# Batch 0's projections with the high parts first, and its small work in another order

### Which function is being tuned?

```python
x = x + layernorm(attn(layernorm(x)))            # then an expert FFN block, untouched
def attn(x):                                     # per batch, 1024 tokens
    xn = layernorm(x) * ln_w + ln_b
    u, v, base = split(silu(xn @ uv_w.T + uv_b)) # 512 + 512 + 128 columns
    q, k = rope(base * gamma + beta)             # 128 wide each
    kernel = square(relu(q @ k.T / sqrt(128) + bias))   # bias = w[j - i + 127]
    out = u * (kernel @ v)                       # 512 wide
    return out @ o_w.T + o_b + x
```

### What was edited?

The first v tiles and u0-u3 are no longer built product by product. Their high x high matmuls go first, then those with the low weights or the low x, each as its operand is there; the sums have the same terms. Transposes of chunk 1 and 2 move in between these, and the warm-ups behind chunk 1 go. VectorE splits the whole v weight itself, normalises chunk 0 before the statistics of chunk 1, and splits the base weights earlier. ScalarE takes base 0 before chunk 2, whose staged copy moves to `kt`. GpSimd no longer splits half of the v weight, fills the flat ends of the bias and makes the shortcut rates behind the first k half, no longer waits for all of xn_lo, and does the shortcut additions behind both factor sets of batch 1. ScalarE's shortcut sums in stage 2 of batch 0 are spread over three score tiles, and the split of the output weights moves two tiles later. The declaration of the semaphore `first_hi` is left out here.

```diff
@@ -212,7 +212,7 @@
         chunk_tiles = ((0, 2), (2, 4), (4, 8))
         chunk_bank = ((W[0], W[1]), (W[2], W[3]), (A[0], A[1]))
         chunk_copy = ((tq[:, 0:2 * P], tq[:, 2 * P:4 * P]), (tqs[:, 0:2 * P], tqs[:, 2 * P:4 * P]),
-                      (tk[:, :], tks[:, :]))
+                      (kt[:, 0, :], kt[:, 1, :]))
 
         last_order = (0, 1, 3, 2)
 
@@ -598,9 +599,13 @@
                 nc.gpsimd.tensor_copy(row[:, high:high + NW], wrow[:, ::-1]).then_inc(row_built, 1)
                 nc.gpsimd.tensor_copy(row[:, high + NW:], wrow[:, 0:1].to_broadcast([P, EXT - high - NW])
                                       ).then_inc(row_built, 1)
+
+            def bias_flat_high():
+                nc.gpsimd.tensor_copy(bias[:, SKEW1:], wrow[:, 0:1].to_broadcast([P, BW - SKEW1])
+                                      ).then_inc(flat_built, 1)
+
+            def bias_flat_low():
                 nc.gpsimd.tensor_copy(bias[:, 0:SKEW0], wrow[:, NW - 1:NW].to_broadcast([P, SKEW0])
-                                      ).then_inc(flat_built, 1)
-                nc.gpsimd.tensor_copy(bias[:, SKEW1:], wrow[:, 0:1].to_broadcast([P, BW - SKEW1])
                                       ).then_inc(flat_built, 1)
 
             def shortcut(b):
@@ -665,14 +670,17 @@
                 rope_k_affine(0, 0)
                 q_sin(0, 0)
                 rope_k(0, 0)
+                bias_flat_high()
                 k_low(0, 0)
+                bias_flat_low()
+                first_shortcut_rates()
                 rope_k_affine(0, 1)
                 rope_k(0, 1)
                 k_low(0, 1)
+                q_sin(0, 1)
                 pool.wait_ge(ow_hi_ready, 1)
                 nc.gpsimd.tensor_tensor(ow_lo[:, :, :], ow_raw, ow_hi[:, :, :].bitcast(f32), ALU.subtract
                                         ).then_inc(ow_split, 1)
-                q_sin(0, 1)
 
             def stage1(c):
                 rope_k_affine(c, 0)
@@ -693,8 +701,8 @@
                     for h in range(NH):
                         normalise(b + 1, h)
                         normalise_once(b + 1, h)
-                        if is_first(b) and h == 0:
-                            shortcut(b)
+                    if is_first(b):
+                        shortcut(b)
                 else:
                     factors(0)
                     factors(1)
@@ -767,9 +775,6 @@
 
             first_rate(0)
             first_rate(1)
-            pool.wait_ge(uvw_v_hi, 1)
-            nc.gpsimd.tensor_tensor(uvw_lo[:, 1, E:2 * E], uvw_raw[:, 1, E:2 * E], uvw_hi[:, 1, E:2 * E].bitcast(f32),
-                                    ALU.subtract).then_inc(uvw_v_split, 1)
             bias_row()
             first_rate(2)
             pool.wait_ge(uvw_u_hi, 1)
@@ -778,10 +783,8 @@
                 es = slice(half * E // 2, (half + 1) * E // 2)
                 nc.gpsimd.tensor_tensor(uvw_lo[:, :, es], uvw_raw[:, :, es], uvw_hi[:, :, es].bitcast(f32),
                                         ALU.subtract).then_inc(uvw_u_split, 1)
-            first_shortcut_rates()
             pool.wait_ge(rope_loaded, 32)
             pool.wait_ge(col_loaded, 16)
-            pool.wait_ge(first_ready, 6)
             first_stage1()
             stage2(0, True)
             stage1(1)
@@ -849,7 +852,8 @@
                 for k in range(KH):
                     gain, shift = col[:, C_LNW + k:C_LNW + k + 1], col[:, C_LNB + k:C_LNB + k + 1]
                     src = chunk_bank[c][k][:, 0:(b - a) * P]
-                    nc.scalar.activation(xn_hi[:, k, a * P:b * P], src, ACT.Identity, bias=shift, scale=gain)
+                    nc.scalar.activation(xn_hi[:, k, a * P:b * P], src, ACT.Identity, bias=shift, scale=gain
+                                         ).then_inc(first_hi, 1)
                     nc.scalar.activation(chunk_copy[c][k], src, ACT.Identity, bias=shift, scale=gain
                                          ).then_inc(first_staged, 1)
 
@@ -923,9 +927,9 @@
 
                 first_v_tile(0)
                 first_v_tile(1)
+                first_base_half(0)
                 first_xn(2)
-                first_base_half(0)
-                act.wait_ge(uvw_v_split, 2)
+                act.wait_ge(uvw_v_split, 1)
                 act.wait_ge(uvw_b_split, 1)
                 act.wait_ge(uvw_u_split, 2)
                 first_u_tile(0)
@@ -984,11 +988,15 @@
                 for n in range(16):
                     if n:
                         kn_high(b, n)
-                    if n == 1 and is_first(b):
+                    if n == 2 and is_first(b):
                         high(0, 1, k_staged, tk, k_hi, k_hi_ready)
+                    if n in (1, 2, 3) and is_first(b):
+                        for t in ((0, 1), (2, 3), (4, 5, 6, 7))[n - 1]:
+                            shortcut(b, t)
+                    if n == 3 and is_first(b):
                         act.wait_ge(ow_loaded, 16)
                         nc.scalar.activation(ow_hi[:, :, :], ow_raw, ACT.Copy).then_inc(ow_hi_ready, 1)
-                    if n in (1, 2):
+                    if n in (1, 2) and not is_first(b):
                         for t in range(TH):
                             shortcut(b, (n - 1) * TH + t)
                     if n == 5 and is_first(b):
@@ -1369,17 +1377,14 @@
                 first_v_bias(0)
                 first_v_bias(1)
                 first_hats(2)
-                dve.wait_ge(uvw_b_hi, 1)
-                nc.vector.tensor_tensor(uvw_lo[:, :, 2 * E:], uvw_raw[:, :, 2 * E:],
-                                        uvw_hi[:, :, 2 * E:].bitcast(f32), ALU.subtract).then_inc(uvw_b_split, 1)
                 first_v_bias(2)
+                first_v_low(0)
                 first_v_bias(3)
-                first_v_low(0)
                 first_v_low(1)
+                dve.wait_ge(rope_loaded, 32)
+                rope_q(0, 0)
                 first_xn_low(2, 0)
                 first_xn_low(2, 1)
-                dve.wait_ge(rope_loaded, 32)
-                rope_q(0, 0)
                 first_v_low(2)
                 first_v_bias(4)
                 rope_q_sum(0, 0)
@@ -1391,9 +1396,11 @@
                 first_v_bias(7)
                 first_v_low(5)
                 dve.wait_ge(bias_loaded, 16)
-                dve.wait_ge(flat_built, 2)
+                dve.wait_ge(flat_built, 1)
+                dve.wait_ge(first_ready, 6)
                 scaled(0, 0)
                 squared(0, 0)
+                dve.wait_ge(flat_built, 2)
                 scaled(0, 1)
                 kn_low(0, 0)
 
@@ -1630,21 +1637,24 @@
 
             dve.wait_ge(x0_loaded, 16)
             first_stats(0)
+            first_hats(0)
             dve.wait_ge(x2_loaded, 16)
             first_stats(1)
-            first_hats(0)
             dve.wait_ge(uvw_v_hi, 1)
-            nc.vector.tensor_tensor(uvw_lo[:, 0, E:2 * E], uvw_raw[:, 0, E:2 * E], uvw_hi[:, 0, E:2 * E].bitcast(f32),
+            nc.vector.tensor_tensor(uvw_lo[:, :, E:2 * E], uvw_raw[:, :, E:2 * E], uvw_hi[:, :, E:2 * E].bitcast(f32),
                                     ALU.subtract).then_inc(uvw_v_split, 1)
+            first_xn_low(0, 0)
             first_hats(1)
-            first_xn_low(0, 0)
             first_xn_low(0, 1)
-            first_xn_low(1, 0)
             dve.wait_ge(xin_loaded, 16)
             first_raw_stats(TH, TH + 2)
+            first_xn_low(1, 0)
+            first_raw_stats(TH + 2, TT).then_inc(first_raw, 1)
             first_xn_low(1, 1)
-            first_raw_stats(TH + 2, TT).then_inc(first_raw, 1)
             first_stats(2)
+            dve.wait_ge(uvw_b_hi, 1)
+            nc.vector.tensor_tensor(uvw_lo[:, :, 2 * E:], uvw_raw[:, :, 2 * E:],
+                                    uvw_hi[:, :, 2 * E:].bitcast(f32), ALU.subtract).then_inc(uvw_b_split, 1)
             dve.wait_ge(col_loaded, 16)
             dve.wait_ge(vb_loaded, 16)
             first_stage1()
@@ -1760,26 +1770,73 @@
                 else:
                     uv(0, bank, slice(2 * E, 2 * E + S), slice(i * HALF, (i + 1) * HALF))
 
+            def first_term(name, k, x_part, w_part, start=False, stop=False):
+
+                i = int(name[1])
+                if name[0] == "v":
+                    xs, ws = slice(i * P, (i + 1) * P), slice(E, 2 * E)
+                    last = nc.tensor.matmul(first_bank[name][:, :], x_part[:, k, xs], w_part[:, k, ws],
+                                            start=start, stop=stop)
+                else:
+                    e, h = i % KE, i // KE
+                    xs, ws = slice(h * HALF, (h + 1) * HALF), slice(e * P, (e + 1) * P)
+                    last = nc.tensor.matmul(first_bank[name][:, :], w_part[:, k, ws], x_part[:, k, xs],
+                                            start=start, stop=stop)
+                if stop:
+                    last.then_inc(uv_done, 1)
+
+            def first_high(names, k):
+                for name in names:
```

(59 more changed lines are left out.)

### What does the profiler show before the change?

The page is one execution under the profiler, slowest core; times in us unless marked ns, Lnnn a source line. Parts: engine busy times, 40 slices in busy tenths (PEclk is TensorE's granted clock), DMA queues, the critical chain, the costliest instruction groups (busy, mean ns, idle before and its releaser), DMA issues.

```text
span 623.4 us, 9619 instructions
## 1 busy us (share of the span) xinstructions
PE 607.6 (97%) x2960; PEld 507.2 (81%) x2960; DVE 486.2 (78%) x912; ACT 386.4 (62%) x669; POOL 299.5 (48%) x355
## 2 busy tenths in 40 slices
PE   8999989999999999999999999999999999999995
PEld 7877878878888878888878878887878787878884
DVE  6879867888977888977978778887686858586765
ACT  4783455674545682556585325678687776869663
POOL 4871903774304874205874020873736455463331
PEclk9999989999999999999999999999999999999999
DMA  7102341003332002422015104336161625346203
GB/s 270 58 1 68 69 101 39 30 2 101 103 68 68 2 34 68 113 55 67 0 35 169 53 3 166 103 107 205 61 202 51 202 73 179 111 144 193 88 5 102
DMA packets 58018, 55.61 MB, mean 89 GB/s; under 512 B 16128, under 2 KB 53760, under 8 KB 57984
## 3 DMA queue, kind: packets, MB, share of 16 engines
q1 hardware_dynamic: 57280, 54.26, 28.7%
q10 hardware_dynamic: 704, 0.93, 0.5%
HBM read 43.24 MB, written 11.94 MB: 89 GB/s over the span
## 4 chain that ended last, share of the span: by engine, by line
PE 74%; ACT 9%; POOL 6%; DVE 5%; issue 4%; DMA 1%; ACTq 0%; DVEq 0%; SPq 0%; POOLq 0%
PE A L61 15%; PE A L62 14%; PE A L63 14%; PE W L61 10%; PE W L63 10%; PE W L62 10%; ACT l L1034 2%; ACT l5T L1049 2%; DVE xa L1529 2%; ACT l_hi L1048 1%; ACT h L1064 1%; POOL x1o L612 1%; DMA xin<-in_x 1%; ACT g L1079 1%; DVE h_lo L1548 1%
## 5 line engine op out<-in xcount | busy, mean ns | idle before, releaser
L891 ACT ACTIVATE kn_hi<-W 128x512 fp32r<-128x512 f32 x64 | 38.0, 594 | 105.2 <-DVE W L1365 105.2
L61 PE MATMUL A<-kn_hi,v_lo 128*128 128x512 f32 x256 | 100.5, 392 | 0.0
L62 PE MATMUL A<-kn_lo,v_hi 128*128 128x512 f32 x256 | 100.4, 392 | 0.0
L63 PE MATMUL A<-kn_hi,v_hi 128*128 128x512 f32 x256 | 100.2, 391 | 0.0
L1548 DVE TENSOR_TENSOR h_lo<-h,h_hi 128x512 fp32r<-128x512 f32 x64 | 47.1, 743 | 40.9 <-ACT h L1064 40.9
L1063 ACT ACTIVATE h_hi<-A,b1c 128x512 fp32r<-128x512 f32 x64 | 44.3, 692 | 38.5 <-PE A L63 31.6
L744 POOL TENSOR_TENSOR w_lo<-w_raw,w_hi 128x512 fp32r<-128x512 f32 x32 | 46.0, 1442 | 40.3 <-ACT w_hi L1090 40.3
L61 PEld LDWEIGHTS A<-kn_hi,v_lo 128*128 128x128 f32 x256 | 48.4, 189 | 10.9 <-issue 0.6
L63 PEld LDWEIGHTS A<-kn_hi,v_hi 128*128 128x128 f32 x256 | 48.5, 189 | 10.3
L62 PEld LDWEIGHTS A<-kn_lo,v_hi 128*128 128x128 f32 x256 | 48.4, 189 | 10.2
L1351 DVE TENSOR_TENSOR kn_lo<-W,kn_hi 128x512 fp32r<-128x512 f32 x64 | 43.9, 686 | 15.2 <-ACT kn_hi L891 13.8
(11 more groups left out here) (238 smaller groups left out, 1722.0 us busy)
## 6 DMA issues: line engine op xcount, KB each, us to landing
w_raw<-in_w SPq DMA_DIRECT2D x16, 1024.0 KB, 7.4
xres<-in_x SPq DMA_DIRECT2D x8, 512.0 KB, 3.6
x_dram<-xres SPq DMA_DIRECT2D x8, 512.0 KB, 3.1
xf<-x_dram SPq DMA_DIRECT2D x16, 256.0 KB, 2.8
xr<-x_dram SPq DMA_DIRECT2D x16, 256.0 KB, 8.7
out<-xr SPq DMA_DIRECT2D x14, 256.0 KB, 2.5
xin<-in_x SPq DMA_DIRECT2D x3, 1024.0 KB, 5.6
hats_dram<-xhat SPq DMA_DIRECT2D x6, 512.0 KB, 2.9
```

The source lines that it names most:

```text
L61: nc.tensor.matmul(out, w_lo, x_hi, start=start, stop=False)
L62: nc.tensor.matmul(out, w_hi, x_lo, start=False, stop=False)
L63: return nc.tensor.matmul(out, w_hi, x_hi, start=False, stop=stop)
L891: nc.scalar.activation(kn_hi[:, n % KR, :], W[n % 2][:, :], ACT.Copy).then_inc(kn_hi_ready, 1)
```

### What were the times without the change?

| what | value |
|---|---|
| median of 3 runs | 624.47 us (623.59 to 624.97) |
| profiled execution, own time / span | 625.24 us / 623.4 us |
| busy share PE, PEld, DVE, ACT, POOL | 97%, 81%, 78%, 62%, 48% |
| chain that ended last | PE 74%, ACT 9%, POOL 6%, DVE 5%, issue 4%, DMA 1% |
| granted TensorE clock | 0.996 of full |

### What did the forecast say?

TensorE, busy for 97% of the span, was taken to set the time. The terms 1.3 - 0.7 + 0.5 + 1.1 summed to 2.2 us won, so 622.3 us, range 620.7 to 624.2.

### Did it help?

The kernel needs nearly the same time, 0.24% less.

The changed kernel takes 622.88 us (median of 20 runs, 622.04 to 623.36) against 624.51 us for the kernel before beside it (20 runs, 622.90 to 625.36): ratio 0.9976, 95% interval 0.9969 to 0.9983, a gain of 1.63 us. The profiled executions took 625.24 us before and 623.26 us after.

A forecast was written before the change was run, and what follows sets the result against it.

The forecast's parts named there:

- The opening: TensorE's first products: high ones start near 9.5 us instead of 11.45, less 0.66 us of transposes; about 1.3 us won.
- The wait at v4: TensorE at v4: third chunk's xn_lo done at 24.5 us against TensorE free at about 23.7; minus 0.7 us.
- The waits at score 0 and score 4: Shortcut rates off GpSimd's way to k_lo: plus 0.5 us; ow_hi and shortcut sums ahead of kn_hi spread out: plus 1.1.
- that batch 0's gain would reach the end almost whole: Loops behind batch 0 are nearly free of TensorE waits, so its 2.2 us should reach the end almost whole.
- The rival named: VectorE and GpSimd side by side longer, third chunk's xn_lo and second half's k_lo 3 to 4 us late: 626.0; slower 0.09.

The follow-up runs named there:

- the first four edits: Additions' move alone on kernel before, 622.59 us; move undone in kernel after, 625.12 us; seven additions left out, after 620.86 us, before 620.88 us.

### Why the prediction hit the number and missed the cause

The forecast was a gain of 2.2 us to 622.3 us, range 620.7 to 624.2; the kernel took 622.88 us against 624.51 us. Direction and range held. The account of where it comes from did not. (A lead is how much earlier TensorE starts the same instruction than in the kernel before. v4 is the fifth v tile of batch 0's projections; its 16 score tiles are scores 0 to 15, about 35 to 100 us into the kernel.)

**Main cause.** The gain is the move of GpSimd's eight shortcut additions (x1o plus the output bias) behind both factor sets of the next batch's normalisation, which the prediction did not weigh at all. With that move alone made on the kernel before, it took 622.59 us against 624.03 us (0.9971, 0.9960 to 0.9982). With the move alone undone in the changed kernel, it took 625.12 us (1.0009, 0.9997 to 1.0021). Before, the additions (6.05 us) delayed the second factor set to 76.4 us; ScalarE, which works in order, sat 5.03 us for it, its rounding of score tile 10 (kn_hi) came at 78.66 us, and TensorE waited 2.29 us at score 13. In five traces with a wait at score 13, that score starts 8.52 to 8.55 us after tile 10's kn_hi (78.66 and 87.18 before, 78.06 and 86.61 after, 77.14 and 85.69 with the move alone, 79.33 and 87.86 with it undone, 77.50 and 86.05 with ow_lo held back), so a lead of TensorE alone can't pass this point.

**In the profiled executions, 1.98 us apart, about 1.6 us lie in the clock.** Behind the wait at score 13 the kernel before ran at a granted clock of 0.54 from 88.5 to 92 us, 0.43 us per product instead of 0.23. TensorE had stood still from about 84.73 us (84.50 plus one step) to 87.18 us, had then worked for 1.5 us at full rate, and the nine products from 88.69 to 92.34 us took 3.65 instead of about 2.05 us: 1.6 us. The changed kernel shows 1.00 there. The Trainium skill gives two levels of this clock, 1.2 and 2.4 GHz (TensorE: Matmul & The Clock Gate, What's actually happening). The spacings of 0.43 and 0.23 us, nearly two to one, agree with that. The lead goes from -1.35 us at score 12 to 0.57 us at score 13 by the shorter wait, and to 2.16 us at score 14 by the clock.

This part of the gain is there only against some of the runs. Of the 20 runs of the kernel before, 12 lie at 624.47 to 625.36 us and 8 at 622.90 to 623.75 us, with nothing between; in the 20 that were taken beside the edited kernels, the upper group alone has a mean granted clock of 0.994 to 0.995, the lower one 0.997 or 0.998. Against the lower group's median of 623.40 us the changed kernel wins 0.5 us, close to the 0.57 us of lead at score 13 that the shorter wait leaves; against the upper one's of 624.91 us it wins 2.0 us. So the forecast's 2.2 us stands beside about 0.5 us of saved waiting and, in part of the runs only, a clock loss of about 1.5 us, of which the changed kernel's 20 runs show nothing. That the lower clock of the upper group lay behind score 13 in every run is inferred from the traces and the listed clocks, not shown run by run.

**The opening: as forecast, in this pair of traces.** The first products without low parts were to win 1.3 us; TensorE came to v4 at 23.65 us (23.19 plus two steps) against 25.12 us, 1.47 us. Since the start of v4 varies by 0.9 to 1.4 us between executions with the same opening, that is no firm measure.

**The wait at v4: mis-sized.** The low part of the third chunk (xn_lo), moved behind the base tile and rope_q, was put at 0.7 us of new wait (its own figures, 24.5 and 23.7 us, make 0.8) and cost 1.3 us (23.65 to 24.95). VectorE's pair of subtractions ended at 24.9 us, not at the 24.5 us estimated, and TensorE resumed from idle.

**The waits at score 0 and score 4: nearly right.** Taking the shortcut rates out of k_lo's way was to win 0.5 us, spreading ScalarE's work ahead of score 4 1.1 us. The lead rose by 0.36 us from v4 to score 0 and by 0.86 us to score 4, where a new wait of 0.50 us for the second half's k_lo took the rest. ScalarE made k_hi of it only behind the third kn_hi, at 44.32 us, and GpSimd had sat 1.78 us for it. After, ScalarE, then GpSimd:

```profile
43.82 0.60 ACT L895 ACTIVATE kn_hi<-W 128x512 fp32r<-128x512 f32 x1 [1.38 <-DVE W L1373]
44.32 0.62 ACT L924 ACTIVATE k_hi<-tk 128x512 fp32r<-128x512 f32 x1
45.02 1.28 POOL L647 TENSOR_TENSOR k_lo<-tk,k_hi 128x512 fp32r<-128x512 f32 x1 [1.78 <-ACT k_hi L924]
```

**The step that failed: that batch 0's gain would reach the end almost whole.** TensorE is busy for 97% of the span, but behind 50 us the pace of batch 0 was set by VectorE and by GpSimd's order. The lead of 1.45 us at score 6 was 0.68 us at score 7 and -1.35 us at score 12. Two collisions on VectorE show where. GpSimd's split of the output weights (ow_lo) now lies at 51.93 to 54.33 us, and VectorE's v_lo beside it took 2.78 us; with ow_lo held back v_lo took 0.68 us, the wait of 0.60 us at score 7 went, score 13 came 0.94 us sooner behind v4, and the kernel took 621.83 us (0.9954, 0.9940 to 0.9968). The additions, moved, lie beside VectorE's four o_lo subtractions, which took 4.68 instead of 2.91 us, and TensorE waited 0.91 us for them; with the additions started behind o_lo these took 2.50 us, that wait went, and the kernel took 621.17 us (0.9942, 0.9929 to 0.9956). So the move, too, gave part of its worth back. With seven of the eight additions left out, the changed kernel and the kernel before took 620.86 and 620.88 us: all the rest of the change, as it stands, is worth nothing that shows at the end.

The Trainium skill has the rule for such pairs (SBUF — State Buffer, Who interferes with whom): a VectorE instruction with two SBUF inputs contends with a GpSimd instruction that reads SBUF, over a port pair that the two share. The traces agree: o_lo<-o,o_hi and v_lo<-xres,v_hi, both with two SBUF inputs, grew, while kn_lo<-W,kn_hi, with one input in PSUM, took 0.68 us at 71.60 us, beside the additions, and 0.69 us elsewhere.

The rival named, low parts 3 to 4 us late and 626.0 us, did not come: xn_lo was 0.4 us later than estimated (24.9 against 24.5 us). That the number came out close is luck: 2.2 us of expected lead was 1.45 us at score 6, all of it was lost, and an unweighed part, with a share of runs at the lower clock in it, brought about as much.

### What carries over to other kernels?

Follow a lead on the busiest engine to the next point where another engine's chain ends last, and ask what sets that point; here ScalarE's rounding of one score tile plus 8.5 us of VectorE's and ScalarE's work fixed it, and the order of a helper's queue 20 us earlier (GpSimd's additions ahead of the factors) was the lever. Look through the list of waits of the whole stage, not only of the stretch that the diff seems to be about: the largest single wait outside the start, 2.29 us, was in it. When bulk work moves on GpSimd, check which VectorE instructions with two SBUF inputs it will then lie beside: the same additions cost about 1.7 us by the medians beside o_lo (622.88 against 621.17 us, 1.61 us in the traces) and little or nothing when started behind it. And look at the single runs before you explain a median: here the kernel before had two groups of runs, and its median depended on how many fell in each.

### What did the runs show of the hardware that was not expected?

Two traces have a wait of about 2.45 us (84.73 to 87.18 us before, 85.40 to 87.86 us with the move undone), and in both it is followed by a lower granted clock: 0.54 at 88.5 to 92 us and 0.50 at 89.5 to 92.5 us. Before, TensorE had been busy without a break from 50 to 84 us. In both it resumed at full rate; the slow products begin 1.5 us later and cost about 1.6 us. The traces of the changed kernel and of the five other variants show 1.00 at 88.5 to 92 us; their longest wait behind 40 us is 1.0 us.

The single runs, which list the mean granted clock, point to the same kernel running both with and without this loss. The kernel before, beside the first four edits, has 11 runs of 623.00 to 624.03 us at 0.997 or 0.998 and 9 runs of 624.87 to 626.38 us at 0.994 or 0.995. With the move undone it is 2 runs (623.64 and 624.38 us) at 0.997 or 0.998 and 10 of 624.83 to 625.83 us at 0.994 to 0.996. All 51 runs of the other six kernels have 0.996 or more. The medians of the two groups of the kernel before, 623.51 and 625.18 us, are 1.67 us apart, about what the slow stretch costs in the trace; 3.5 us at 0.54 would lower the mean clock by 0.0026 (an estimate from the trace's figures). Compared group with group, the move alone wins 0.92 us over the runs without the loss (622.59 against 623.51 us), and with the move undone the upper group is that of before (625.19 against 625.18 us). A run without a trace does not show where its lower clock lay, and the two traced executions with the slow stretch list 0.996, so the clock alone does not sort every run. Why the same wait costs clock in one run and not in the next stays open.

A GpSimd instruction and its VectorE partner both stretch: the eight additions took 6.05 us where most of them lay clear of o_lo's four instructions and 7.41 us beside them, and o_lo took 2.5 us alone and 4.7 us beside them.
